# Gathers by one-hot in a two-layer GNN: one fp32 matmul on an fp32 table in place of three bf16 matmuls, with one of the one-hots made on ScalarE

### What does this kernel compute?

```python
# layer 0, for each of 4 heads
feats = jnp.maximum(x @ W1h + b1h, 0.0) @ W2h + b2h
f_src, f_dst = feats[src], feats[dst]
x_cat = jnp.concatenate([f_src, f_dst, elem[:, None]], axis=1)
score = (x_cat @ awh + abh)[:, 0]
w = jnp.exp(score - jnp.max(score))
pooled = segment_sum(w[:, None] * f_dst, src);  row_sum = segment_sum(w, src)
h = pooled / row_sum[:, None]
# layer 1
Q, K, V = enh @ Wq + bq, enh @ Wk + bk, enh @ Wv + bv          # 4 heads of 64
mod_k = K[src] + 0.2 * rel_w[edge_relations][:, None, :]
scores = jnp.einsum('ehd,ehd->eh', Q[dst], mod_k) / D ** 0.5
ex = jnp.exp(scores - segment_max(scores, dst)[dst])
w = ex / segment_sum(ex, dst)[dst]
agg = segment_sum(w[:, :, None] * V[src], dst)
out = msgs.reshape(N, H * D) @ Wo + bo          # msgs: agg, or V for a node without edges
```

### What was edited?

The table becomes fp32, `[P, NW, ROWW]`, and the one-hots that multiply it become fp32 too. Each gather is one fp32 matmul in place of three bf16 ones that add up in PSUM. The work that split a value into parts goes: in `prepare` two tensor ops on GpSimd and two copies on ScalarE for each window, in `layer0_nodes` two tensor ops on VectorE and two copies on ScalarE. In `layer0_edges` the one-hot of the source is no longer made on VectorE but on ScalarE, as relu(1 - |source - lane|), two passes over 256 columns, two groups ahead. The small gather of the relation in `layer1_scores` keeps its three bf16 parts.

```diff
@@ prepare, GpSimd
-                def split_rest(c):
-                    ...
-                    for w in range(CW):
-                        pool.wait_ge(s.f_hi, c * CW + w + 1)
-                        nc.gpsimd.tensor_tensor(ftmp[:, w, :], ftmp[:, w, :], part(w, 0), ALU.subtract).then_inc(s.f_res, 1)
-                        if w >= 2:
-                            third(w - 2)
-                    third(CW - 2)
-                    third(CW - 1)
@@ prepare, ScalarE
-                    act.wait_ge(s.f_lo, c * CW)
-                    for w in range(CW):
-                        hi = t.table3[:, bass.ds(c * CW + w, 1), 0:HEADS * FH].rearrange("p a f -> p (a f)")
+                    for w in range(CW):
                         act.wait_ge(s.f_made, c * CW + w + 1)
-                        nc.scalar.activation(ftmp[:, w, :], ps_f[w % 2][:, 0:HEADS * FH], ACT.Copy).then_inc(s.f_copied, 1)
-                        nc.scalar.activation(hi, ps_f[w % 2][:, 0:HEADS * FH], ACT.Copy).then_inc(s.f_hi, 1)
-                        if w >= 2:
-                            second_part(w - 2)
-                    second_part(CW - 2)
-                    second_part(CW - 1)
+                        nc.scalar.activation(t.table[:, bass.ds(c * CW + w, 1), 0:HEADS * FH].rearrange("p a f -> p (a f)"),
+                                             ps_f[w % 2][:, 0:HEADS * FH], ACT.Copy).then_inc(s.f_kept, 1)
@@ layer0_edges
-        hot = sb("hot", [P, EL, 2, GE], BF16)
+        hot = sb("hot", [P, EL, 2, GE], F32)
+        away = sb("away", [P, 2, GE], F32)
@@ layer0_edges, VectorE
-                    nc.vector.tensor_scalar(hot[:, b, 0, :], wide[:, b, 0, :], t.lane[:, 0:1], None, ALU.is_equal)
                     nc.vector.tensor_scalar(hot[:, b, 1, :], wide[:, b, 1, :], t.win_lane[:, bass.ds(g, 1)], None,
-                                            ALU.is_equal).then_inc(hot_made[b], 1)
+                                            ALU.is_equal).then_inc(dst_hot[b], 1)
@@ layer0_edges, TensorE
-                        pe.wait_ge(hot_made[b], r + 1)
+                        pe.wait_ge(src_hot[b], r + 1)
 
                         pe.wait_ge(picked[(b - 2) % EL], TPG * (r + (b >= 2)))
                         for q in range(TPG):
-                            for k in range(3):
-                                last = nc.tensor.matmul(ps_a[b % 2][:, q, 0:NW * HEADS], hot[:, b, 0, q * P:(q + 1) * P],
-                                                        t.table3[:, :, k * ROWW + HD:k * ROWW + HEADS * FH:FH],
-                                                        start=k == 0, stop=k == 2)
+                            last = nc.tensor.matmul(ps_a[b % 2][:, q, 0:NW * HEADS], hot[:, b, 0, q * P:(q + 1) * P],
+                                                    t.table[:, :, HD:HEADS * FH:FH], start=True, stop=True)
                         last.then_inc(a_ready[b], 1)
+                        pe.wait_ge(dst_hot[b], r + 1)
                         pe.wait_ge(f_copied[(b - 2) % EL], r + (b >= 2))
                         for q in range(TPG):
-                            for k in range(3):
-                                feats = t.table3[:, bass.ds(win, 1), k * ROWW:k * ROWW + HEADS * FH].rearrange("p a f -> p (a f)")
-                                last = nc.tensor.matmul(ps_f[b % 2][:, q, 0:HEADS * FH], hot[:, b, 1, q * P:(q + 1) * P], feats,
-                                                        start=k == 0, stop=k == 2)
+                            feats = t.table[:, bass.ds(win, 1), 0:HEADS * FH].rearrange("p a f -> p (a f)")
+                            last = nc.tensor.matmul(ps_f[b % 2][:, q, 0:HEADS * FH], hot[:, b, 1, q * P:(q + 1) * P], feats,
+                                                    start=True, stop=True)
                         last.then_inc(f_ready[b], 1)
@@ layer0_edges, ScalarE
+                def src_one_hot(r, b):
+                    act.wait_ge(wide_in[b], 16 * (r + 1))
+                    act.wait_ge(src_hot[(b - 2) % EL], r + (b >= 2))
+                    nc.scalar.activation(away[:, b % 2, :], wide[:, b, 0, :], ACT.Abs, bias=t.minus_lane[:, 0:1]).then_inc(away_made[b], 1)
+                    act.wait_ge(away_made[b], r + 1)
+                    act.wait_ge(a_ready[b], r)
+                    nc.scalar.activation(hot[:, b, 0, :], away[:, b % 2, :], ACT.Relu, bias=t.ones[:, 0:1], scale=-1.0).then_inc(src_hot[b], 1)
+
                 act.wait_ge(s.row_zero, 1)
-                def turn(r):
-                    ...
-                rounds(act, NG // EL, turn)
+                def row_parts(r, b):
+                    ...
+                with_ahead(act, EL, 2, src_one_hot, row_parts)
@@ layer0_nodes, VectorE and ScalarE
-                def queries_rest(c):
-                    ...
-                def second_part(c, w):
-                    ...
-                    act.wait_ge(s.q_lo, c * CW)
                     for w in range(CW):
                         k, b = c * CW + w, w % 2
                         act.wait_ge(s.projected, k + 1)
-                        nc.scalar.activation(qtmp[:, w, :], ps_qk[b][:, 0:D], ACT.Copy)
-                        nc.scalar.activation(t.table3[:, bass.ds(k, 1), 0:D].rearrange("p a m -> p (a m)"), ps_qk[b][:, 0:D], ACT.Copy).then_inc(s.q_hi, 1)
+                        nc.scalar.activation(t.table[:, bass.ds(k, 1), 0:D].rearrange("p a m -> p (a m)"), ps_qk[b][:, 0:D], ACT.Copy)
@@ layer1_scores
-        hot = sb("hot", [P, EL, GE], BF16)
+        hot = sb("hot", [P, EL, GE], F32)
...
                         for q in range(TPG):
-                            for k in range(3):
-                                nc.tensor.matmul(ps_q[b % BANKS][:, q, :], hot[:, b, q * P:(q + 1) * P],
-                                                 t.table3[:, bass.ds(win, 1), k * ROWW:k * ROWW + D].rearrange("p a m -> p (a m)"),
-                                                 start=k == 0, stop=k == 2)
+                            nc.tensor.matmul(ps_q[b % BANKS][:, q, :], hot[:, b, q * P:(q + 1) * P],
+                                             t.table[:, bass.ds(win, 1), 0:D].rearrange("p a m -> p (a m)"), start=True, stop=True)
```

More of the change, by code:

```diff
@@ L145, in prepare @@
         hid = sb("hid", [P, HEADS * 2, CW * P], F32)
-        ftmp = sb("ftmp", [P, CW, HEADS * FH], F32)
         rec = sb("rec", [P, EPP, 8], F32)
@@ L184, in prepare @@
         s = sems("rest_in pad_set const_set ident_set tri_set x_in w_in e_in prep w2x_set x_turned xt_copied hid_made "
-                       "hid_kept f_made f_copied f_hi f_res f_mid f_lo x_staged d counted totals "
+                       "hid_kept f_made f_kept x_staged d counted totals "
                        "neutral_set rows16_set fill_set ranked written")
@@ L243, in _ @@
                           allow_small_or_imprecise_dtypes=True).then_inc(s.const_set, 1)
+                pool.iota(t.minus_lane[:, :], pattern=[[0, 1]], base=0, channel_multiplier=-1,
+                          allow_small_or_imprecise_dtypes=True).then_inc(s.const_set, 1)
                 pool.iota(t.trash[:, :], pattern=[[0, 1]], base=TRASH, channel_multiplier=1,
@@ L287, in turn @@
                     pool.tensor_copy(x_now[:, :, :], t.x[:, bass.ds(c * CW + CW, CW), :]).then_inc(s.x_staged, 1)
-                    split_rest(c)
                 rounds(pool, CH - 1, turn)
-                split_rest(CH - 1)
             @block.tensor
@@ L294, in _ @@
                 pe.wait_ge(s.ident_set, 2)
-                pe.wait_ge(s.const_set, 10)
+                pe.wait_ge(s.const_set, 11)
                 def turn(c):
@@ L327, in turn @@
                         if w < 2:
-                            pe.wait_ge(s.f_hi, c * CW)
+                            pe.wait_ge(s.f_kept, c * CW)
                         else:
-                            pe.wait_ge(s.f_hi, c * CW + w - 1)
+                            pe.wait_ge(s.f_kept, c * CW + w - 1)
                         nc.tensor.matmul(ps_f[w % 2][:, 0:HEADS * FH], t.ones[0:1, 0:P], b2x[0:1, :, :].rearrange("p h f -> p (h f)"),
@@ L409, in _ @@
                 dve.wait_ge(s.e_in, 16 * 8)
-                dve.wait_ge(s.const_set, 10)
+                dve.wait_ge(s.const_set, 11)
                 step_done(nc.vector.tensor_scalar(low_i[:, :], src_i[:, :], P - 1, None, ALU.bitwise_and))
@@ L517, in layer0_edges @@
         s = sems("d turn load_turn row_zero recorded")
-        rec_in, wide_in, hot_made, a_ready, f_ready = slot_sems("rec_in wide_in hot_made a_ready f_ready", EL)
+        rec_in, wide_in, away_made, src_hot, dst_hot, a_ready, f_ready = slot_sems("rec_in wide_in away_made src_hot dst_hot a_ready f_ready", EL)
         picked, terms_in, at_set, summed, f_copied = slot_sems("picked terms_in at_set summed f_copied", EL)
@@ L533, in turn @@
                                      t.rec_dram[bass.ds(e0, GE), :].rearrange("(q p) c -> p q c", p=P)).then_inc(rec_in[b], 16)
-                        sp.wait_ge(hot_made[b], r)
```

(49 more changed lines are left out.)

### What does the profiler show before the change?

The page is one execution under the profiler, slowest core; times in us unless marked ns, Lnnn a source line. Parts: engine busy times, 40 slices in busy tenths (PEclk is TensorE's granted clock), DMA queues, the critical chain, the costliest instruction groups (busy, mean ns, idle before and its releaser), DMA issues. The chain is left out here.

```text
span 2347.1 us, 56323 instructions
## 1 busy us (share of the span) xinstructions
PE 1717.8 (73%) x8406; PEld 1101.3 (47%) x8407; DVE 1701.3 (72%) x5446; ACT 1264.4 (54%) x7207; POOL 1472.0 (63%) x2042
## 2 busy tenths in 40 slices
PE   7579798888888629996867777767674056666685
PEld 5456565555555426664324444444443034444452
DVE  1994487777777649998536777777776568888757
ACT  3223343333333329994336777787775068778610
POOL 2111477777777759994007777777773078888682
PEclk8778887666676669998985555565555589999955
DMA  3034366555565339993249999998994056666601
GB/s 98 6 108 150 85 170 168 155 155 153 148 150 147 94 115 270 271 268 107 90 136 256 261 264 264 265 259 266 261 254 123 1 164 179 175 178 179 134 12 43
DMA packets 405941, 386.33 MB, mean 165 GB/s; under 512 B 104368, under 2 KB 364974, under 8 KB 405766
## 3 DMA queue, kind: packets, MB, share of 16 engines
q1 hardware_dynamic: 346054, 216.70, 35.6%
q0 software_dynamic: 59840, 169.14, 22.4%
HBM read 271.70 MB, written 120.64 MB: 167 GB/s over the span
## 5 line engine op out<-in xcount | busy, mean ns | idle before, releaser
L677 POOL DMA_INDIRECT rows_by_src<-layer_edges_row,layer_edges_at x440 | 432.7, 983 | 145.7 <-issue 142.8
L1181 ACT ACTIVATE layer_scores_prod<-layer_scores_prod 128x64 f32<-128x64 f32 x1760 | 422.8, 241 | 137.2 <-DVE layer_scores_prod L1151 133.9
L1106 PE MATMUL layer_scores_ps_q<-all_table,layer_scores_hot 128*128 x1320 | 309.8, 404 | 175.3 <-DVE layer_scores_hot_r L1134 174.3
L1092 POOL DMA_INDIRECT layer_scores_key<-keys,layer_scores_at x220 | 208.8, 949 | 205.8 <-DVE layer_scores_at L1138 139.1
L1181 ACT ACTIVATION_READ_ACCUMULATOR layer_scores_prod<-layer_scores_prod (+1 forms) x1760 | 327.9, 186 | 0.0
L634 PE MATMUL layer_edges_ps_a<-all_table,layer_edges_hot 128*128 128x100 bf16 x1320 | 275.2, 358 | 64.9 <-DVE layer_edges_hot L549 62.3
L1453 PE MATMUL layer_sum_ps<-layer_sum_rhs,layer_sum_hot 128*128 128x261 f32 x880 | 228.9, 401 | 122.3 <-POOL layer_sum_rhs L1376 89.2
L1106 PEld LDWEIGHTS layer_scores_ps_q<-all_table,layer_scores_hot 128*128 128x128 bf16 x1320 | 163.0, 125 | 252.7 <-issue 203.6
L642 PE MATMUL layer_edges_ps_f<-all_table,layer_edges_hot 128*128 x1320 | 265.1, 356 | 9.9 <-ACT layer_edges_row L662 9.5
L767 PE MATMUL layer_sum_ps<-layer_sum_rhs,layer_sum_hot 128*128 128x260 f32 x880 | 220.5, 409 | 56.5 <-POOL layer_sum_rhs L735 56.5
L1092 POOL DMA_INDIRECT layer_scores_both<-keys_and_values,layer_scores_at x220 | 208.7, 949 | 67.1 <-issue 66.8
(11 more groups left out here) (281 smaller groups left out, 3295.0 us busy)
## 6 DMA issues: line engine op xcount, KB each, us to landing
layer_sum_rin<-rows_by_src SPq DMA_DIRECT2D x220, 264.0 KB, 3.2
values_by_slot<-layer_scores_both SPq DMA_DIRECT2D x110, 260.0 KB
layer_sum_vin<-values_by_slot SPq DMA_DIRECT2D x110, 260.0 KB
layer_edges_wide<-edge_rows SPq DMA_DIRECT2D x220, 128.0 KB, 3.7
layer_scores_wide<-edge_rows SPq DMA_DIRECT2D x220, 128.0 KB
rows_by_src<-prepare_neutral SPq DMA_DIRECT2D x50, 264.0 KB
rows_by_src<-layer_edges_row,layer_edges_at POOLq DMA_INDIRECT x440
all_edge<-edge_records SPq DMA_DIRECT2D x220, 8.0 KB
```

Of the source, the lines that this page charges most:

```text
L677: pool.indirect_dma_start(t.rows_dram, bass.IndirectOffsetOnAxis(ap=at[:, b, q:q + 1], axis=0), row[:, b, q, :], None, bounds_check=NROWS - 1,
L1092: pool.indirect_dma_start(gathered(b, q), None, t.key_dram if b % 2 == 0 else t.both_dram, bass.IndirectOffsetOnAxis(ap=at[:, b, q:q + 1], ...
L1106: nc.tensor.matmul(ps_q[b % BANKS][:, q, :], hot[:, b, q * P:(q + 1) * P], t.table3[:, bass.ds(win, 1), k * ROWW:k * ROWW + D].rearrange(" ...
L1181: last = nc.scalar.activation(terms, terms, ACT.Copy, accum_out=t.score[:, bass.ds(g * TPG + q, 1), h])
```

### How long did it take before?

| | before |
|---|---|
| median of 3 runs | 2354.95 us (2354.68 to 2357.54) |
| span of the profiled execution | 2347.1 us |
| PE (matmul) busy | 1717.8 us, 73% |
| PEld (weight load) busy | 1101.3 us, 47% |
| DVE busy | 1701.3 us, 72% |
| ACT busy | 1264.4 us, 54% |
| POOL busy | 1472.0 us, 63% |

### What was expected?

GpSimd's indirect DMAs were taken to pace both edge stages (0 us); removed splits give -3 us at prepare's end, perhaps -3 at its chunk ends and -5 in layer0_nodes: -11 us, 2344 us, range 2328 to 2366.

### What happened to the run time?

Run time went down by 0.72%.

| | before | after |
|---|---|---|
| median of 4 runs | 2354.81 us (2350.30 to 2357.54) | 2338.34 us (2335.29 to 2341.78) |
| ratio | | 0.9928, 95% interval 0.9909 to 0.9947 |
| span of the profiled execution | 2347.1 us | 2338.8 us |
| PE, PEld busy | 1717.8, 1101.3 us | 1720.2, 1170.4 us |
| DVE, ACT, POOL busy | 1701.3, 1264.4, 1472.0 us | 1675.2, 1423.1, 1432.7 us |

The change saves 16.5 us in the medians. With the interval of the ratio, the saving is 12 to 21 us (2354.81 times 0.0053 and 0.0091). The two profiled executions differ by only 8.3 us. Executions of one kernel scatter by several microseconds, so the traces are used here for mechanisms, and the medians for the size.

The account below looks back on a forecast made before the run.

Parts of the forecast that it names:

- Both edge stages keep GpSimd's pace: layer0_edges and layer1_scores: GpSimd's indirect DMAs, 2.57 and 2.50 us a group, set the time; cheaper matmuls save 0 us.
- Cost of the fp32 gathers: Edge stages: about 0.52 us a tile, 1.04 us a group for the destination, 0.5 to 0.9 for the strided source.
- The strongest way to slower: layer0_edges: strided read 1.65 us a group, clock at half, TensorE 3.2 us; +140 us, 2485 us; any slower result 0.15.
- Tail of prepare: End of prepare: ScalarE and GpSimd run on about 3 us behind the last features; removing the splits gives -3 us.
- Chunk ends in prepare: Chunk ends of prepare, behind the edge ranking: removing the splits gives perhaps -3 us.
- layer0_nodes, 5 us: layer0_nodes: second-part copies (1.05 us) and doubled Q copy precede the next chunk's transposes at four chunk ends; -5 us.
- Moving the source's one-hot to ScalarE: layer0_edges: VectorE loses one one-hot, ScalarE gains about 0.75 us, to 1.75 us; neither reaches 2.5 us, so 0 us.

### Why was the prediction right, and which terms it mis-sized?

The main cause: the change saves 16.5 us of 2355 because the work that split each table value into three bf16 parts is gone from the two node stages, prepare and layer0_nodes. There TensorE waits behind ScalarE, and ScalarE waits in prepare for GpSimd. Most of the saving, 11.6 us by the medians, is in prepare. With that work put back, and the new fp32 gathers kept, the kernel took 2358.15 us, ratio to before 1.0012 (0.9997 to 1.0026). With it away and the old bf16 gathers kept, the kernel took 2338.78 us, as the changed kernel's 2338.34.

- **Both edge stages keep GpSimd's pace, 0 us: right.** The forecast was that GpSimd's indirect DMAs set the time of both stages whatever the gathers cost. Before and after, GpSimd issues 94 indirect DMAs in 120 us of layer0_edges and 120 in 150 us of layer1_scores; the stages took 584.8 and 567.3 us before, 585.6 and 567.9 after. TensorE's busy time fell in layer0_edges (from 106.05 to 96.22 us in 120) and rose a little in layer1_scores (from 108.23 to 112.52 us in 150), both without effect.
- **Cost of the fp32 gathers: a bit under what came.** Forecast were 1.04 us a group for the destination and 0.5 to 0.9 for the strided source; busy times of 282.1 and 213.3 us over 220 groups give 1.28 and 0.97. The granted clock was 0.89 in that stage, not 1.00. With the two passes that make the source's one-hot, ScalarE was busy 1.8 us a group (83.98 us in 120), as forecast. The Trainium skill, page "FP8 and Floating Point Precision", section "TensorE Precision Notes", has true fp32 at four passes through the array. The traces come near to that for contiguous columns: a 261-column fp32 product costs 0.52 us (228.4 us over 440, at full clock), and three bf16 ones on 264 columns cost 0.43 (0.86 us for the six of a group, at full clock at the end of layer0_edges before), so fp32 costs 3.6 times one bf16 product and saves nothing over three.
- **The strongest way to slower did not come.** It needed the strided fp32 read at 1.65 us a group and a clock that stays at half, with nearly 2 us for the destination. Its sum has a slip: the two make 3.6 us a group and not 3.2, and so some 230 us more for layer0_edges and not 140. The read took 0.97 us, and the clock went up, from 0.67 to 0.89.
- **Tail of prepare, the work behind its last feature matmul, 3 us: right.** From TensorE's last feature matmul to the next stage took 4.3 us before (252.5 to 256.8) and 1.4 after (249.8 to 251.2).
- **Chunk ends in prepare, "perhaps 3 us": mis-sized, and the term that put the forecast 6 us high.** With the split put back in prepare alone the kernel took 2349.94 us, so tail and chunk ends together are worth 11.6 us, not 6. In the traces before and after, the transposes at the starts of the fourth and fifth chunk take 3.7 and 1.6 us less, 5.3 in place of 3, and the edge counts that TensorE waits for come 3.2 us earlier (123.7 against 126.8 us), for which the forecast had nothing. With the tail's 2.9 us that makes 11.4. In this pair of traces prepare shrank by only 5.6 us, since two chunks of feature matmuls came at a lower granted clock (0.64 and 0.59 against 0.75) and took 6.6 us more. What the forecast left out is that GpSimd's subtractions run beside VectorE's ordering of the edges, and that each holds up the other. With ScalarE's two extra copies put back but not GpSimd's subtractions the kernel took 2342.87 us: 7.1 of the 11.6 us (6.4 by the ratios to before, each of which is known to 4 or 5 us) hang on the subtractions and on ScalarE's waits for them. With both splits put back, a subtraction that takes 0.68 us alone took 6.42 us beside a VectorE operation of 5.89 us on 5500 columns, and ScalarE, which waited for it in order, kept TensorE from the next chunk for 3.9 us; before, a subtraction of 2.83 us at the same place went with a wait of 3.85 us. In the other direction, four of VectorE's 25 masks took 0.92 to 0.94 us before and not 0.55, and masks and scans together make 2.7 of the 3.2 us by which the counts were later. The Trainium skill, page "SBUF — State Buffer", section "Who interferes with whom", says that a VectorE operation with both inputs in SBUF contends with GpSimd's reads; its section "SBUF: two separate sides" has the one that comes second fully blocked until the first ends. The trace with both splits put back agrees: the subtraction ended 0.54 us behind the wide operation (171.99 against 171.45 us).
- **layer0_nodes, 5 us: right in the trace, 2.8 us in the medians.** With the split put back there alone the stage took 137.5 us against 131.9, and the kernel 2341.17 us. Over this stage and the next, the five traces without the split work took 699.8 to 700.6 us and the three with it 706.4 to 708.6. The traces of before and after differ by 9.4 us in layer0_nodes. Most of what is over 5.6 us is clock: before, TensorE idled 1.46 us at the transposes and 1.84 us two windows later, the granted clock of that chunk was 0.93, and the next four matmuls took 3.59 us where they take 1.98 at full clock. In after the idle times were 0.3 to 0.4 and 1.24 us, the clock stayed at 1.00 in three of five chunks, and those matmuls took 1.96 us. With the split back, the waits came back (1.55 and 1.71 us), but slow matmuls came in three of the five chunks (2.76, 2.44 and 3.58 us), against four before and two after, so no run ties this share to the change.
- **Moving the source's one-hot to ScalarE: left at 0, worth about 4 us here.** With that one-hot made in fp32 on VectorE the kernel took 2342.55 us and layer0_edges 592.0 us. VectorE was not full (2.10 us of 2.61 a group); GpSimd's indirect DMAs took 1002 ns on average instead of 984, and all 48 of the slow ones fell on one of VectorE's one-hots. Before, with both one-hots on VectorE in bf16, 8 of 312 were slow in the same 400 us. The move offsets a cost that two fp32 one-hots bring, so it shows in no comparison with before.

How far the parts add up: put back one at a time the two splits cost 11.6 and 2.8 us, put back together 19.8 us, against 16.5 us between before and after. Each ratio's interval is 3 to 5 us wide to either side, so no more than that should be read from the differences.

### What carries over to other kernels?

Before counting what a cheaper matmul saves, look for the engine whose issue rate is the same in every stretch of the stage: here GpSimd's 1.29 us per indirect DMA in layer0_edges made TensorE's, ScalarE's and even the clock's changes there free of effect. Look for the gain of such a rewrite where the data is prepared, and count a helper's small operation on GpSimd not at its own duration but at that of the VectorE operation it may stand behind, and with all that waits in order behind it. Putting one part back with its result thrown away separates the parts of a change. When the parts are smaller than the scatter, the trace must show the mechanism, and two traces are compared only after the stretches whose work is the same, but whose clock differs, are taken off.

### What did the runs show of the hardware?

- GpSimd and VectorE hold each other up. A GpSimd subtraction on 264 columns took 0.68 us alone and 6.42 us beside a VectorE comparison of two tiles on 5500 columns; some of VectorE's masks took 0.94 us beside GpSimd, and 0.55 us alone. With two fp32 one-hots on VectorE, 48 of 307 indirect DMAs on GpSimd took 1.12 us on average in place of 0.98; all 48 overlapped the second one-hot, as 158 of the 307 did.
- The 100-column strided gather took 358 ns a matmul in bf16 and 379 ns in fp32, two instructions a product, so it went from 1.25 us a group (275.2 us over 220) to 0.97: the strided gather gained from fp32, while the contiguous one of 264 columns lost a little (from 265.1 us over 220 groups to 282.1). The granted clocks differ, 0.67 in the first case and 0.89 in the second.
- With the fp32 gathers TensorE was busy for less of the time in layer0_edges (96.22 us of 120 in place of 106.05), and its granted clock was higher, 0.89 in place of 0.67. In layer1_scores it was busy for a little more (112.52 us of 150 in place of 108.23), and the clock was higher too, 0.76 in place of 0.56.
- In prepare, which asks the same features of TensorE in every kernel, the feature matmuls of one chunk took from 14.5 to 22.2 us in these traces, by the granted clock of that stretch, 0.88 and 0.55. Over three chunks that made up to 10 us between two traces (48.1 and 58.5).
